# A mixture layer with low-rank corrections: rows beside the router, a masked half at a time, one W2 product for two slots; and, in masked attention, scores ahead of queries

### What does this kernel compute?

```python
def _L2_ffn_ref(hidden_states, Wg, W1, W2, W3, A1, B1, A2, B2, A3, B3):
    B, S, H, F, E, R, K = (2, 128, 256, 896, 8, 32, 2)
    ...
    x = hidden_states.reshape(-1, h)
    probs = jax.nn.softmax((x @ Wg.T).astype(jnp.float32), axis=-1)
    rw, sel = jax.lax.top_k(probs, K)
    rw = (rw / rw.sum(axis=-1, keepdims=True)).astype(x.dtype)
    base1 = x @ W1.T
    base3 = x @ W3.T
    a1_all = jnp.einsum('th,erh->ter', x, A1)
    a3_all = jnp.einsum('th,erh->ter', x, A3)
    out = jnp.zeros_like(x)
    for k in range(K):
        e = sel[:, k]
        mask = jax.nn.one_hot(e, nE, dtype=x.dtype)
        a1 = _gather_slot(a1_all, e)
        a3 = _gather_slot(a3_all, e)
        lora1 = jnp.einsum('ter,efr->tf', mask[:, :, None] * a1[:, None, :], B1)
        lora3 = jnp.einsum('ter,efr->tf', mask[:, :, None] * a3[:, None, :], B3)
        x2 = jax.nn.silu(base1 + lora1) * (base3 + lora3)
        down = x2 @ W2.T
        a2 = _gather_slot(jnp.einsum('tf,erf->ter', x2, A2), e)
        lora2 = jnp.einsum('ter,ehr->th', mask[:, :, None] * a2[:, None, :], B2)
        out = out + (down + lora2) * rw[:, k:k + 1]
    ...

def _L3_xattn_ref(text_hidden, vision_tokens, vision_mask, Wq, Wk, Wv, Wo):
    ...
    scores = jnp.einsum('bhtd,bhsd->bhts', q, k) / scale
    scores = jnp.where(mask, scores, -jnp.inf)
    attn = jax.nn.softmax(scores, axis=-1)
    ...
    out = jnp.einsum('bhts,bhsd->bhtd', attn, v)
    ...
```

### What does the change do?

Low-rank layer: the rows of the first token half are made right behind the router's matmuls, and the others between the table matmuls; high and low rows are written where the masked difference will stand. VectorE alone multiplies by the masks, in operations over both chunks: half 0 before the loop, half 1 inside the first two units of it. W2 is applied once to the sum of the two slots' x2, which VectorE adds and ScalarE and VectorE split; A2 still takes each slot. The first add into `u` is a copy, its memset goes, and the low part of the small weights moves from GpSimd to VectorE. Masked attention: `scores(j)` is issued ahead of `project(j + 2)`.

```diff
@@ xattn_phase, tensor
             for j in range(HEAD_STEPS + 5):
                 u, p = j // 2 + AHEAD, late_pair(j)
+                if not normed and j < HEAD_STEPS:
+                    scores(j)
                 if j + 2 < HEAD_STEPS:
                     project(j + 2)
-                if j < HEAD_STEPS:
+                if normed and j < HEAD_STEPS:
                     scores(j)
...
@@ lora_phase
-    rows = [(w, c, half) for w in range(2) for c in range(CH) for half in range(2)]
+    rows = [(w, c, half) for half in range(2) for w in range(2) for c in range(CH)]
+    row_bank = (4, 5, 2, 3, 6, 7, 4, 5)
...
@@ tensor, behind the logits
-            pe.wait_ge(parts_ready, 1)
...
-            for n, (w, c, half) in enumerate(rows):
-                if n >= 2:
-                    pe.wait_ge(row_lo_ready, n - 1)
...
-            pe.wait_ge(row_lo_ready, len(rows))
-            pe.wait_ge(am_ready, 4 * len(rows))
...
+            pe.wait_ge(small_hi_ready, 1)
+            pe.wait_ge(small_lo_ready, 1)
+            for n in range(4):
+                make_row(n)
+            pe.wait_ge(parts_ready, 1)
...
+            for n in range(4):
+                make_table(2 * n)
+                make_table(2 * n + 1)
+                make_row(4 + n)
             pe.wait_ge(row_lo_ready, len(rows))
...
-            def add_y(j, half, n, s):
+            def add_a2(j, n, s):
 
                 pe.wait_ge(x2_hi_ready, j + 1)
                 pe.wait_ge(x2_lo_ready, j + 1)
-                for c in range(CH):
-                    at = W2 + c * P
-                    mm3(pe, y[c][half], w_hi[s][:, at:at + P], w_lo[s][:, at:at + P], x2_hi[n][:, :], x2_lo[n][:, :],
-                        False, False)
                 need(pe, a2_masked, j)
                 for c in range(CH):
                     at = A2 + c * P
                     last = mm3(pe, a2_ps[:, c, :], w_hi[s][:, at:at + P], w_lo[s][:, at:at + P], x2_hi[n][:, :],
                                x2_lo[n][:, :], True, True)
+                last.then_inc(a2_made, 1)
+
+            def add_y(pair, half, s):
+
+                pe.wait_ge(sum_hi_ready, pair + 1)
+                pe.wait_ge(sum_lo_ready, pair + 1)
+                for c in range(CH):
+                    at = W2 + c * P
+                    last = mm3(pe, y[c][half], w_hi[s][:, at:at + P], w_lo[s][:, at:at + P], sum_hi[:, :], sum_lo[:, :],
+                               False, False)
                 last.then_inc(y_done, 1)
...
@@ tensor, in a unit
+                            if static(b) and b == 0:
+                                pe.wait_ge(am_ready, 8 * half + 4 * n + 2 * w + 2)
...
-                            if n == 1:
-                                add_y(j - 1, half, 0, s)
-                            elif half == 1:
-                                add_y(j - 1, 0, 1, s)
-                            else:
-                                add_y(j - 1, 1, 1, 1 - s)
...
+                        elif n == 1:
+                            add_a2(j - 1, 0, s)
+                        elif half == 1:
+                            add_a2(j - 1, 1, s)
+                            add_y(b * 2, 0, s)
+                        else:
+                            add_a2(j - 1, 1, 1 - s)
+                            add_y(b * 2 - 1, 1, 1 - s)
...
@@ vector
+            def mask_factors(half, n):
...
+                for w in range(2):
+                    for out, rows_of in ((am_hi[w][n], am_hi[w][1]), (am_lo[w][n], am_lo[w][1])):
+                        dve.tensor_tensor(out[:, :, cols], f32(rows_of[:, :, cols]), by, ALU.mult).then_inc(am_ready, 1)
...
@@ vector, in a unit
+                        if n == 1:
+                            pair = b * 2 + half
+                            dve.wait_ge(x2_lo_ready, j + 1)
+                            dve.tensor_tensor(act32[1][:, :], act32[0][:, :], act32[1][:, :], ALU.add)\
+                                .then_inc(summed, 1)
                         if not (static(b) and j == 0):
                             mask_rows(j - 1, half if n == 1 else 1 - half, 1 - n)
+                        if n == 1:
+                            dve.wait_ge(sum_hi_ready, pair + 1)
+                            need(dve, y_done, pair)
+                            dve.tensor_tensor(sum_lo[:, :], act32[1][:, :], f32(sum_hi[:, :]), ALU.subtract)\
+                                .then_inc(sum_lo_ready, 1)
+                        if static(b) and b == 0 and half == 0:
+                            mask_factors(1, n)
...
```

More of the change, by code:

```diff
@@ L1962, in lora_phase @@
     raw = k.sb("l_raw", [P, WEND], F32)
-    w_hi = [k.sb(f"l_w_hi{s}", [P, WEND], F32R) for s in range(2)]
-    w_lo = [k.sb(f"l_w_lo{s}", [P, WEND], F32R) for s in range(2)]
+    w_hi, w_lo = [k.sb("l_w_hi0", [P, WEND], F32R)], [k.sb("l_w_lo0", [P, WEND], F32R)]
+    routing = k.at
+    w_hi.append(k.sb("l_w_hi1", [P, WEND], F32R))
+    w_lo.append(k.sb("l_w_lo1", [P, WEND], F32R))
     early = k.at
@@ L1969, in lora_phase @@
     late = k.at
-    k.at = early
+    k.at = routing
     rw = k.sb("l_rw", [P, CH, experts], F32)
@@ L1986, in lora_phase @@
     k.cmp_eq = k.sb("l_cmp_eq", [P, TILES * 64], BF16)
+    assert k.at <= early
     k.at = early
@@ L1992, in lora_phase @@
     u = k.sb("l_u", [P, CH, TOK], F32)
+    diff = u
     loop = k.at
@@ L1995, in lora_phase @@
     masked = k.sb("l_masked", [P, CH, HALF], F32)
-    products = k.at
     x2_hi = [k.sb(f"l_x2_hi{n}", [P, HALF], F32R) for n in range(2)]
     x2_lo = [k.sb(f"l_x2_lo{n}", [P, HALF], F32R) for n in range(2)]
+    k.at = k.ctx32_at
+    sum_hi, sum_lo = k.sb("l_sum_hi", [P, HALF], F32R), k.sb("l_sum_lo", [P, HALF], F32R)
     k.at = loop
     small_raw = k.sb("l_small_raw", [P, SMALL_END], F32)
[L2002 to L2006, removed]
     mask = [k.cen, k.sq]
@@ L2011, in sem @@
         return k.sem(f"l_{name}")
-    small_loaded, raw_loaded, chain_sem, zeroed = sem("small_loaded"), sem("raw_loaded"), sem("chain"), sem("zeroed")
+    rw_loaded, small_loaded, select_loaded, raw_loaded = (
+        sem("rw_loaded"), sem("small_loaded"), sem("select_loaded"), sem("raw_loaded"))
+    chain_sem, zeroed = sem("chain"), sem("zeroed")
     small_hi_ready, small_lo_ready, router_hi, router_lo = (
@@ L2031, in lora_phase @@
     logits_ps = k.bank[7][:, 0:TILES * experts].rearrange("p (t e) -> p t e", e=experts)
-    tables = [mask[0][:, 0, :], mask[0][:, 1, :], mask[1][:, 0, :], mask[1][:, 1, :], diff[:, 0, :], diff[:, 1, :],
-              weight_row[:, 0, :], weight_row[:, 1, :]]
-    rows = [(w, c, half) for w in range(2) for c in range(CH) for half in range(2)]
+    tables = [(0, mask[0][:, 0, :]), (1, mask[0][:, 1, :]), (4, diff[:, 0, :]), (5, diff[:, 1, :]),
+              (6, weight_row[:, 0, :]), (7, weight_row[:, 1, :]), (2, mask[1][:, 0, :]), (3, mask[1][:, 1, :])]
+    rows = [(w, c, half) for half in range(2) for w in range(2) for c in range(CH)]
+    row_bank = (4, 5, 2, 3, 6, 7, 4, 5)
     units = blocks * 4
@@ L2054, in _ @@
         def _(sp):
[L2055 removed]
+            sp.dma_start(rw[:, :, :], a["l_router"]).then_inc(rw_loaded, 16)
             sp.dma_start(small_raw[:, :], a["l_small"]).then_inc(small_loaded, 16)
[L2057 removed]
+            sp.dma_start(select[:, :], a["l_select"]).then_inc(select_loaded, 16)
             sp.dma_start(raw[:, :], a["l_w"][0, :, :]).then_inc(raw_loaded, 16)
@@ L2077, in _, with make_row, make_table @@
             last.then_inc(logits_ready, 1)
+            def make_row(n):
+                w, c, half = rows[n]
+                if n >= 6:
+                    pe.wait_ge(row_lo_ready, n - 5)
+                cols = slice(half * HALF, (half + 1) * HALF)
+                for f in range(CH):
+                    at = (A1, A3)[w] + f * D + c * P
+                    last = mm3(pe, k.bank[row_bank[n]], small_hi[:, at:at + P], small_lo[:, at:at + P],
+                               k.h_hi[:, f, cols], k.h_lo[:, f, cols], f == 0, f == CH - 1)
+                last.then_inc(row_made, 1)
+            def make_table(n):
+                if n == 1:
+                    pe.wait_ge(row_lo_ready, 4)
+                elif n >= 2:
+                    pe.wait_ge(table_copied, n - 1)
+                at = tables[n][0] * P
+                for half in range(2):
+                    last = pe.matmul(k.bank[2 * (n % 2) + half], select[:, at:at + P],
+                                     parts_t[:, half * HALF:(half + 1) * HALF], start=True, stop=True)
+                last.then_inc(table_made, 1)
+            pe.wait_ge(small_hi_ready, 1)
+            pe.wait_ge(small_lo_ready, 1)
+            for n in range(4):
+                make_row(n)
             pe.wait_ge(parts_ready, 1)
@@ L2083, in _ @@
             last.then_inc(turned, 1)
+            pe.wait_ge(select_loaded, 16)
             pe.wait_ge(parts_t_ready, 1)
-            for n in range(len(tables)):
-                if n >= 2:
[L2087 to L2094, removed]
```

(118 more changed lines are left out.)

4 lines of the change are left out of this document (3 added, 1 removed).

### What does the profiler show before the change?

One profiled execution on the slowest core, in us unless ns is written; L12 is line 12 of the kernel. 1 busy time (PEld: TensorE's weight loads), 2 busy tenths in 40 slices (PEclk: granted clock), 3 DMA queues, 4 the chain that ended last, 5 costly groups with the idle time before them and its releaser, 6 DMA issues. The chain is left out here.

```text
span 2083.8 us, 29579 instructions
## 1 busy us (share of the span) xinstructions
PE 1811.3 (87%) x9880; PEld 1443.0 (69%) x9932; DVE 1178.3 (57%) x2370; ACT 817.1 (39%) x1684; POOL 471.5 (23%) x344
## 2 busy tenths in 40 slices
PE   3369998999997999997788764999989999779998
PEld 3257766999995777775444442888778888657776
DVE  4644446888883444444655336555457777454444
ACT  1213336777761333331343412222145565323332
POOL 0012216554531222122100024354300000012221
PEclk7559998999996999998866666999989999869999
DMA  2011112000001111111000010000030000101110
GB/s 76 0 34 46 45 47 91 2 1 2 2 2 43 46 45 45 45 38 48 2 5 3 4 51 0 31 31 15 1 122 1 2 1 1 40 15 46 45 45 35
DMA packets 19228, 60.14 MB, mean 29 GB/s; under 512 B 3888, under 2 KB 4784, under 8 KB 18224
## 3 DMA queue, kind: packets, MB, share of 16 engines
q1 hardware_dynamic: 18400, 57.55, 8.5%
q10 hardware_dynamic: 720, 1.18, 0.1%
HBM read 57.42 MB, written 1.31 MB: 28 GB/s over the span
## 5 line engine op out<-in xcount | busy, mean ns | idle before, releaser
L504 POOL TENSOR_TENSOR f_w_lo<-f_raw,f_w_hi 128x768 fp32r<-128x768 f32 x74 | 136.2, 1841 | 568.5 <-ACT f_w_hi L468 568.5
L78 PE MATMUL psum<-h_hi,f_w_hi 128*128 128x512 f32 x592 | 239.5, 405 | 0.0
L80 PE MATMUL psum<-h_lo,f_w_hi 128*128 128x512 f32 x592 | 236.2, 399 | 0.0
L79 PE MATMUL psum<-h_hi,f_w_lo 128*128 128x512 f32 x592 | 236.2, 399 | 0.0
L491 ACT ACTIVATE f_a_hi<-f_act 128x512 fp32r<-128x512 f32 x148 | 93.7, 633 | 359.9 <-DVE f_act L541 341.3
L537 DVE TENSOR_TENSOR f_gated<-f_silu,psum 128x512 f32<-128x512 f32 x148 | 101.8, 688 | 234.0 <-PE psum L80 234.0
L544 DVE TENSOR_TENSOR f_a_lo<-f_act,f_a_hi 128x512 fp32r<-128x512 f32 x148 | 102.5, 692 | 103.5 <-ACT f_a_hi L491 103.5
L78 PE MATMUL psum<-f_a_hi,f_w_hi 128*128 128x512 f32 x296 | 143.9, 486 | 4.3 <-DVE f_a_lo L544 4.3
L79 PEld LDWEIGHTS psum<-h_hi,f_w_lo 128*128 128x128 f32 x592 | 113.3, 191 | 27.8
L78 PEld LDWEIGHTS psum<-h_hi,f_w_hi 128*128 128x128 f32 x592 | 113.5, 192 | 27.2 <-issue 1.1
L80 PEld LDWEIGHTS psum<-h_lo,f_w_hi 128*128 128x128 f32 x592 | 113.1, 191 | 27.7
(11 more groups left out here) (371 smaller groups left out, 4823.8 us busy)
## 6 DMA issues: line engine op xcount, KB each, us to landing
f_raw<-in_f_w SPq DMA_DIRECT2D x74, 384.0 KB, 3.0
x_raw<-in_x_w SPq DMA_DIRECT2D x8, 768.0 KB, 4.3
l_raw<-in_l_w SPq DMA_DIRECT2D x7, 768.0 KB, 4.3
x_raw<-in_x_w SPq DMA_DIRECT2D x8, 640.0 KB, 3.9
r_w<-in_r_w SPq DMA_DIRECT2D x1, 1152.0 KB, 7.2
x<-in_x SPq DMA_DIRECT2D x1, 1024.0 KB, 6.1
q_w<-in_fside SPq DMA_DIRECT2D x1, 1024.0 KB, 4.8
x_wk<-in_x_wk SPq DMA_DIRECT2D x1, 1024.0 KB, 4.9
```

The source lines that it names most:

```text
L78: pe.matmul(out, w_hi, v_hi, start=first, stop=False)
L79: pe.matmul(out, w_lo, v_hi, start=False, stop=False)
L80: return pe.matmul(out, w_hi, v_lo, start=False, stop=last)
L504: pool.tensor_tensor(w_lo[s][:, :], raw[s][:, :], f32(w_hi[s][:, :]), ALU.subtract)\
```

### What were the times without the change?

| | |
|---|---|
| median of three runs | 2078.18 us (2073.28 to 2084.59) |
| the profiled execution: its time, its span | 2085.78 us, 2083.8 us |
| granted TensorE clock, mean of the span | 0.891 |
| TensorE matmul busy | 1811.3 us, 87% |
| VectorE busy | 1178.3 us, 57% |
| ScalarE busy | 817.1 us, 39% |
| GpSimd busy | 471.5 us, 23% |

### Faster or slower?

Run time went down by 3.1%.

| | before | after |
|---|---|---|
| median of four runs | 2081.08 us (2073.28 to 2084.59) | 2017.17 us (2005.08 to 2019.67) |
| ratio, 95% interval | 1 | 0.9686 (0.9637 to 0.9736) |
| profiled execution, time | 2085.78 us | 2015.68 us |

The time fell by 64 us, 3.1%. The profiled executions differ by 70.2 us in span, and the starts of the phases say where. A phase begins with the centring of its input; the table takes the first such VectorE operation of the low-rank layer, of masked attention and of the last phase, and their differences.

A forecast was written before the change was run, and what follows sets the result against it. All three changed places were taken to sit on the path that sets the end, with TensorE waiting ahead of the low-rank loop, saturated in it, and waiting in attention. 26 + 16 + 28 = 70 us, so 2008 us, range 1990 to 2032.

The forecast's parts named there:

- three gains: Low-rank layer and masked attention: 26 us ahead of the loop, 16 us in it, 28 us in attention, sum 70 us.
- 26 us ahead of the low-rank loop: Ahead of the low-rank loop: it starts about 30 us earlier and pays about 4 us back in its first units.
- 16 us in that loop: Low-rank loop: one W2 product for two slots drops 84 matmuls, 19 us; with some TensorE waits, 16 us counted.
- 28 us in masked attention: Masked attention: scores first opens the ring, gaining half a microsecond over some 56 steady steps, 28 us.
- TensorE's own work: Masked attention: with scores first, TensorE's own work, about 3.4 us, sets the step, which takes 3.9 us before.
- the 56 steps of the forecast: Masked attention: some 56 steady steps, each to gain half a microsecond, 28 us.
- The ring of waits: Masked attention: TensorE waits for the low query part, made by VectorE only after the scores; a step takes 3.9 us.
- the two reasons given: Ahead of the loop: rows moved beside router and among tables, only half the tokens masked; about 30 us earlier start.
- Masking half by half: Ahead of the loop: masking only half the tokens there, part of the 30 us; the rest costs about 4 us.
- a microsecond of waiting in some blocks: Low-rank loop: VectorE's two more operations per pair make TensorE wait about a microsecond in some blocks; 16 us counted.
- the stretching: Low-rank loop: a VectorE operation takes 3.23 us where GpSimd's weight split runs beside it.

### Why was the prediction right, and where its terms were not?

The forecast was 2008 us; 2017.17 us was measured, against 2081.08 us before. It named three gains: 26 us ahead of the low-rank loop, 16 us in that loop and 28 us in masked attention. The direction and the sum held, but one of the three gains does not exist and one was put 10 to 14 us too small. That these two errors nearly cancelled was luck.

**The main cause: the order of scores and queries in masked attention.** That edit alone, on the kernel before, gave 36.3 us of the 64 us (ratio 0.9823, 0.979 to 0.9856). The step fell from 3.92 to 3.28 us, and in the steady part TensorE no longer pauses. The mechanism was right in outline: TensorE computed the next queries, then the scores, and VectorE, whose queue begins with the scores, made what TensorE needed for going on. The size was too small: TensorE's own work was put at 3.4 us a step and is 3.28 us, so a step gained 0.64 us and not half a microsecond; over the 56 steps of the forecast that is 36 us, and the phase got 37.6 us shorter with the edit alone. In the full change it got 42.4 us shorter. The other 4.8 us came in the phase's opening, where the granted clock was 1.00 in place of 0.89; why is not shown, and in variants of the kernel after, with the same order, the phase took from 249.4 to 254.5 us, so they are not a firm gain. The ring of waits (queries, scores, VectorE's queue, next queries) was told too narrowly: it was said to close through the low query part. TensorE paused for that part (0.27 us a step), but longer for the low part of the mixed keys (0.40 us), which stands in the same queue behind the scores. With the low query part alone made early, and TensorE's order as before, the pause for it went, the one for the keys stayed, and the step was 3.71 us. With the scores sent first the whole queue can start earlier, and both pauses go.

**Ahead of the low-rank loop: right in size, and in one of the two reasons given.** The loop was to start 30 us earlier and pay 4 us back; the first gate (the first product of x1's SiLU and x3) came 35.9 us earlier, and the first block took 7.2 us more (32.49 us for 25.34 us). Net 28.8 us, for 26 us forecast. What is left to explain it are the rows, made beside the router and between the tables, and the masks, which VectorE now makes alone and no longer row by row; no run parts these two. Masking half by half, forecast as a part of it, did nothing: with all masks ahead of the loop the layer took 266.24 us, with half of them in the loop 266.31 us, which fits a first block that VectorE's work sets, as this work is the same either way.

**The loop: this step failed.** The forecast: one W2 product for two slots drops 84 matmuls of 0.227 us, 19 us, less a microsecond of waiting in some blocks, 16 us in all. Measured: nothing. With W2 applied per slot again the layer took 266.39 us, with the sum 266.31 us. A block went from 27.46 us to between 26.1 and 27.4 us, where 108 matmuls at 0.227 us are 24.5 us, and the end of the loop grew by 4 us. TensorE waited for VectorE's mask, up to 1.7 us at a time. The forecast had counted the stretching only beside GpSimd's weight split, once a block; it also happens beside GpSimd's add, four times a block. VectorE's weighting took 0.85 us on average before and 1.71 us after, because VectorE, with two more operations per pair of units, hardly pauses any more between mask and gate (behind the first gate, its waits for TensorE there fell from 58.5 us to 9.1 us over the loop), and so starts the weighting while more of the add of that mask is still to run. Two experiments show that it takes both: with the add cut to 8 columns a block took 24.75 us and TensorE did not wait in the loop; with the two new operations cut to 8 columns it took about 25.4 us. Contention with the add, which the longer queue sharpened, is the cause.

### What carries over to other kernels?

When a change takes work from the full engine and gives some to another, look at that other engine's queue in one period, with the stretch it suffers beside GpSimd, before counting the saved matmuls: here 10% of a loop's matmuls bought nothing. Where a recurring wait stands behind a product that TensorE sends late, try sending that product first; it adds no instruction, and won most here. Gains inside one phase are read from that phase's own length, as untouched phases differ between executions by more than such gains.

### What did the runs show of the hardware?

In this kernel, an operation of VectorE that reads two SBUF tiles and starts while GpSimd's add or weight split runs is not slowed in proportion, it waits until that one is over: in the loop after, the weightings and low parts that met one ended 0.54 to 0.56 us behind it, however early they began, with lengths of up to 3.2 us for 0.69 us alone. The gate, with one operand in PSUM, took 0.67 to 0.69 us in every overlap. And where VectorE's low part of the sum had begun first, GpSimd's add took 2.78 us for 2.40 us. The Trainium skill says this in "SBUF — State Buffer", section "SBUF: two separate sides": the port pair that the two engines share is an exclusive lock, held for the whole instruction, and a VectorE operation with two SBUF inputs contends for it with a GpSimd operation that reads SBUF. The trace agrees: the 0.55 us behind GpSimd's end are most of the 0.69 us that the operation takes alone.

Sharing the masks between the two engines kept both busy for longer than VectorE alone needs. Groups by line before (VectorE's and GpSimd's mask products, side by side in time):

```profile
L2306 DVE TENSOR_TENSOR l_am_lo<-l_row_lo,cen 128x512 fp32r<-128x512 f32 x8 | 14.1, 1756 | 0.0
L2242 POOL TENSOR_TENSOR l_am_lo<-l_row_lo,l_diff 128x512 fp32r<-128x512 f32 x8 | 13.8, 1723 | 0.0
...
L2239 POOL TENSOR_TENSOR l_am_hi<-l_row_hi,l_diff 128x512 fp32r<-128x512 f32 x8 | 10.2, 1271 | 34.2 <-ACT l_row_hi L2198 34.2
...
L2303 DVE TENSOR_TENSOR l_am_hi<-l_row_hi,cen 128x512 fp32r<-128x512 f32 x8 | 10.0, 1254 | 0.0
```

and two of VectorE's after, alone, from its timeline:

```profile
1262.64 1.22 DVE L2345 TENSOR_TENSOR l_am_hi<-l_am_hi,cen 128x1024 fp32r<-128x1024 f32 x1
1263.78 1.22 DVE L2345 TENSOR_TENSOR l_am_lo<-l_am_lo,cen 128x1024 fp32r<-128x1024 f32 x1
```

Before, both engines were busy for about 24 us each with 16 products of 512 columns each. After, VectorE does 1024 columns in 1.22 us alone, so an estimate for the whole of it is 16 x 1.22 = 19.5 us on one engine. Measured, the 16 sum up to 23.6 us, because two of them met GpSimd's first weight split and copy and took 4.51 and 2.06 us. The Trainium skill's "GPSIMD Engine Reference", section "Performance versus the Vector engine", puts the time of GpSimd's elementwise add of 2048 columns at 1.96 times that of VectorE's. Here 2.40 us for GpSimd's add of 1024 columns stands beside 1.22 us for VectorE's product of 1024, 1.97 times, so the trace agrees as far as an add can be held beside a product.
